# Graph kernel: the second node pass split, its g1 part into the first pass and its rest beside the two edge layers

**Profile.** The page is one execution under the profiler, slowest core; times in us unless marked ns, Lnnn a source line. Parts: engine busy times, 40 slices in busy tenths (PEclk is TensorE's granted clock), DMA queues, the critical chain, the costliest instruction groups (busy, mean ns, idle before and its releaser), DMA issues.

```text
span 4277.6 us, 38670 instructions
## 1 busy us (share of the span) xinstructions
PE 1869.9 (44%) x10654; PEld 1488.3 (35%) x10654; DVE 2700.2 (63%) x5055; ACT 1354.8 (32%) x2808; POOL 2672.8 (62%) x2705
## 2 busy tenths in 40 slices
PE   5700078888856641000000002461561688666663
PEld 2200056666634420000000001461451576565553
DVE  9959967887889965676753313683582475444442
ACT  0012255565533321111110001301311301887773
POOL 8877776400058876777757777657757100578787
PEclk9955588998867765555555556786786896666665
DMA  6567777766534434334332223523623411121221
GB/s 232 217 230 244 245 225 224 221 215 204 191 116 124 124 83 106 109 115 120 109 90 59 76 76 115 154 57 99 175 62 100 137 38 52 49 62 56 58 58 29
DMA packets 353879, 540.59 MB, mean 126 GB/s; under 512 B 207936, under 2 KB 220074, under 8 KB 353670
## 3 DMA queue, kind: packets, MB, share of 16 engines
q1 hardware_dynamic: 271910, 438.60, 31.8%
q0 software_dynamic: 81760, 99.52, 9.8%
HBM read 271.64 MB, written 270.30 MB: 127 GB/s over the span
## 4 chain that ended last, share of the span: by engine, by line
POOL 39%; DVE 18%; issue 17%; PE 12%; DMA 8%; ACT 4%; SPq 1%; POOLq 0%; DVEq 0%; ACTq 0%
POOL arena L1304 20%; POOL result L1299 8%; POOL work L1304 7%; POOL slot_rows L1299 4%; DMA work<-slot_rows 4%; DMA arena<-in_x 3%; PE banks L1824 3%; PE banks L1843 2%; PE banks L1852 2%; DVE arena L560 1%; DVE arena L546 1%; PE banks L1716 1%; DVE t_stat L551 1%; DVE t_stat L544 1%; PE banks L1810 1%
## 5 line engine op out<-in xcount | busy, mean ns | idle before, releaser
L1299 POOL DMA_INDIRECT result<-work,outi x392 | 476.0, 1214 | 430.9 <-DVE work L1007 309.7
L1304 POOL DMA_INDIRECT arena<-input_and_place_by_node,src_i x252 | 306.4, 1216 | 473.0 <-DVE arena L678 398.5
L1299 POOL DMA_INDIRECT slot_rows<-work,dsafe x392 | 387.9, 990 | 227.1 <-issue 151.0
L1304 POOL DMA_INDIRECT arena<-g_by_node_and_edge,m_idx x392 | 436.9, 1114 | 121.2 <-issue 119.2
L1304 POOL DMA_INDIRECT work<-in_x,dsafe x392 | 431.3, 1100 | 117.4 <-issue 62.2
L1304 POOL DMA_INDIRECT arena<-h_by_node_and_edge,m_idx x392 | 408.2, 1041 | 119.5 <-issue 119.2
L603 DVE SCALAR_TENSOR_TENSOR work<-work 128x1024 f32<-128x1024 f32 (+1 forms) x77 | 116.6, 1515 | 309.3 <-ACT work L1625 239.1
L1785 PE MATMUL banks<-last_run,carry 128*128 128x64 f32 x4 | 1.1, 362 | 578.7 <-DVE last_run L825 578.7
L1702 PE MATMUL banks<-ident,arena 128*128 128x128 f32 x392 | 70.4, 309 | 398.0 <-DMA arena<-in_x 397.2
L1810 PE MATMUL banks<-ident,work 128*128 128x128 f32 x520 | 106.1, 341 | 309.3 <-DMA work<-slot_rows 166.7
L859 DVE TENSOR_TENSOR work<-work,ends 128x896 f32<-128x896 f32 x28 | 46.7, 1669 | 307.5 <-DMA work<-h_by_node_and_edge 280.9
(11 more groups left out here) (329 smaller groups left out, 6407.5 us busy)
## 6 DMA issues: line engine op xcount, KB each, us to landing
slot_rows<-work SPq DMA_DIRECT2D x60, 832.0 KB, 7.9
work<-slot_rows SPq DMA_DIRECT2D x130, 384.0 KB, 3.3
arena<-in_x SPq DMA_DIRECT2D x96, 512.0 KB, 5.4
input_and_place_by_node<-arena SPq DMA_DIRECT2D x49, 528.0 KB, 2.7
arena<-input_and_place_by_node SPq DMA_DIRECT2D x49, 512.0 KB
g_by_node_and_edge<-arena SPq DMA_DIRECT2D x49, 512.0 KB, 2.7
h_by_node_and_edge<-arena SPq DMA_DIRECT2D x49, 512.0 KB, 2.7
arena<-x_of_destination SPq DMA_DIRECT2D x56, 448.0 KB, 4.2
```

Of the source, the lines that this page charges most:

```text
L1299: pool.indirect_dma_start(out=table[:, :], out_offset=bass.IndirectOffsetOnAxis(ap=idx, axis=0), in_=of, in_offset=None, bounds_check=boun ...
L1304: pool.indirect_dma_start(out=to, out_offset=None, in_=table[:, :], in_offset=bass.IndirectOffsetOnAxis(ap=idx, axis=0)).then_inc(signal, 16)
```

**Old kernel.**

| | us |
|---|---|
| median of 3 runs | 4274.05 |
| lowest, highest | 4269.33, 4275.37 |
| the profiled execution, its own time | 4279.36 |
| its span in the profile | 4277.6 |
| busy: PE, DVE, ACT, POOL | 1869.9, 2700.2, 1354.8, 2672.8 |
| first node pass, from VectorE's first waited-for block | 286 to 543 |
| second node pass | 543 to 1192 |
| first edge layer | 1195 to 1630 |
| second edge layer, to the gather of h_last | 1633 to 2219 |
| projections, scores, softmax, output of the edges | 2219 to 4278 |

**Computes.**

```python
h = jnp.maximum(_layernorm(x, axis=-1), 0.0)
x = x + _L0_gnn_ref(h, edge_index, L0_gnn_W1, L0_gnn_b1, L0_gnn_W2, L0_gnn_b2)
h = jnp.maximum(_layernorm(x, axis=-1), 0.0)
x = x + _L1_gnn_ref(h, edge_attr_64, src, dst, edge_type_32, L1_gnn_relation_weight, L1_gnn_res_w1, L1_gnn_res_w2)
return x
```

**Modification.**

- g1 is made in the first pass. ScalarE copies the 64 words of each normed row out of the pass's own buffer (`t_flat`), so that nothing is read back; `halves(b - 3)` follows block b of the first pass. In TensorE's program the g1 part stands alone.
- x1, norm, h and output are Q_STEPS = 52 steps. `beside_e` places 14 of them (one behind each second group of the first edge layer), `beside_d` places 38 behind the groups of the second (one or two a group). g1 and x are loaded again, into a ring of QX = 5 blocks, in which x1 is made in place by two instructions of 1024 columns where there were four of 512.
- The edges' transposes and products have one bank each instead of two.
- The first edge layer waits for g1 alone; `nodes_done` stands ahead of the projections, where the clearing and the loading of the relations' weights are now too.
- GpSimd's gathers by source wait for the last flat copy as well. SP stores x of the destinations in turns 7 + 5 (g - 12) / 2 of the pass.

```diff
+QX = 5
+Q_STEPS = NB + 3
+Q_EARLY = 14
...
+        def beside_e(g):
+
+            return range(g * Q_EARLY // GE, (g + 1) * Q_EARLY // GE)
+
+        def beside_d(g):
+
+            late = Q_STEPS - Q_EARLY
+            return range(Q_EARLY + g * late // GE, Q_EARLY + (g + 1) * late // GE)
...
             def t_rows(b):
                 st = t_stat[:, b % 2]
                 after(dve, t_out[b % 2], 16 * (b // 2))
+                after(dve, T["flat"], b - 1)
...
+            def q_x1(b):
+                x1 = qx[:, b % QX]
                 dve.wait_ge(q_in[b % 3], 32 * (b // 3 + 1) + (16 if b == NB - 1 else 0))
-                link(tt(x1, qg1[:, b % 2, at], qx[:, b % 3, at], ALU.add), Q["added"], n + 1)
-                tt(cols(x1), cols(x1), b2_over(CB // 2), ALU.add).then_inc(Q["x1"], 1)
+                link(tt(x1, qg1_in[:, b % 2], x1, ALU.add), Q["added"], b + 1)
+                tt(cols(x1), cols(x1), b2_over(CB), ALU.add).then_inc(Q["x1"], 1)
...
             def step_q(k):
-                if 3 <= k < NB + 3:
+                if k < NB:
+                    q_x1(k)
+                if 1 <= k <= NB:
+                    q_variance(k - 1)
+                    q_h_rows(k - 1)
+                if k >= 3:
                     q_result(k - 3)
-                if k < NB:
-                    q_x1(2 * k)
-                if 1 <= k <= NB:
-                    q_variance(k - 1)
-                if k < NB:
-                    q_x1(2 * k + 1)
-                if 1 <= k <= NB:
-                    q_h_rows(k - 1)
                 if k < NB:
                     q_centre(k)
...
             for g in range(GE):
                 step_e(g)
+                for k in beside_e(g):
+                    step_q(k)
...
             for g in range(GE):
                 step_d(g)
+                for k in beside_d(g):
+                    step_q(k)
...
             def load_q(b):
-                sp.wait_ge(t_out[b % 2], 16 * (b // 2 + 1))
-                after(sp, Q["turned"], 2 * (b - 2))
-                after(sp, Q["added"], 2 * (b - 2))
-                at = b * BROWS
-                load(cols(qh0[:, b % 3]), node_rows[at:at + BROWS, 0:D].rearrange("(p c) f -> p c f", c=CB), q_in[b % 3])
+                after(sp, Q["added"], b - 1)
+                after(sp, Q["out"], b - QX + 1)
+                load(qg1_in[:, b % 2], node_block(g1_t, b), q_in[b % 3])
...
             all_landed(pool, t_out, ROWS_STORED)
+            pool.wait_ge(T["flat"], NB)
             gather(last_row[:], node_rows, last_i[:, 0:1], placed)
...
+            def t_flat(b):
+
+                act.wait_ge(T["h"], 2 * (b + 1))
+                after(act, Q["turned"], 2 * (b - 2))
+                copy(cols(qh0[:, b % 3]), trows[:, b % 2, :, 0:D]).then_inc(T["flat"], 1)
...
+            for b in range(NB + 4):
+                step_t(b)
+                if b == 3:
+                    q_turned(0)
+                if b >= 3:
+                    halves(b - 3)
 
             def step_q(k):
-                if k == 0:
-                    q_turned(0)
-                    halves(0)
-                halves(k + 1)
-
-            over_nodes(step_t, step_q)
+
+                if 0 <= k - 2 < NB:
+                    for n in (2 * k - 4, 2 * k - 3):
+                        q_h_turned(n)
+                    for n in (2 * k - 4, 2 * k - 3):
+                        q_o_rows(n)
+                if 1 <= k <= NB:
+                    q_root(k - 1)
...
                 activation(dsq, dxc, ACT.Square).then_inc(S["square"], 1)
+                for k in beside_d(g):
+                    step_q(k)
+                    if k < NB:
+                        q_square(k)
                 act.wait_ge(S["var"], GE + g + 1)
                 activation(st[:, 3, :], st[:, 2, :], ACT.Sqrt).then_inc(S["std"], 1)
```

More of the change, by code:

```diff
@@ L326, in build @@
         consts, prep, prep_pe, prep_act = sem("pool_steps"), sem("prep_steps"), sem("prep_products"), sem("prep_roots")
-        T = sems("t", "steps centered square var std h")
+        T = sems("t", "steps centered square var std h flat")
         t_in, t_out = ring("t_x_loaded", 3), ring("t_rows_stored")
@@ L847, in _ @@
             all_landed(dve, d_h, EDGE_ROWS)
[L848 removed]
+            nodes_done(dve)
             oc = oe
+            oc.do(v.memset(rel_sb, 0.0))
+            at_step["zero"] = oc.n
             oc.did(v.memset(by_feature(pmat)[:, :, GT:SC], 0.0))
@@ L1448, in q_o_rows @@
                 after(act, Q["out"], b - 1)
-                copy(qlk[:, b % 2, at], bank(6 + n % 2)).then_inc(Q["os"], 1)
+                copy(qlk[:, b % 2, at], bank(4 + n % 2)).then_inc(Q["os"], 1)
             def q_root(b):
@@ L1498, in e_turned @@
                 after(act, S["h"], 2 * g + c - 1)
-                copy(eat[:, c * MM:c * MM + w], bank(c)[:, 0:w]).then_inc(S["at"], 1)
+                copy(eat[:, c * MM:c * MM + w], bank(0)[:, 0:w]).then_inc(S["at"], 1)
             def e_hidden(g, c):
@@ L1523, in _ @@
                 e_hidden(g, 1)
+                for k in beside_e(g):
+                    if k < NB:
+                        q_square(k)
             act.wait_ge(fix["pe"], 2)
-            copy(fix_t[0:D, :], bank(1)[0:D, 0:P]).then_inc(fix["act"], 1)
+            copy(fix_t[0:D, :], bank(0)[0:D, P:2 * P]).then_inc(fix["act"], 1)
             act.wait_ge(fix["pe"], 3)
@@ L1731, in q_residual @@
                     at = slice(k * P, (k + 1) * P)
-                    ins = matmul(bank(6 + n % 2)[:, at], qht[:, n % 2, at], res1_sb[:], start=True, stop=True)
+                    ins = matmul(bank(4 + n % 2)[:, at], qht[:, n % 2, at], res1_sb[:], start=True, stop=True)
                 ins.then_inc(Q["o"], 1)
             q_turn(0)
-            for n in range(QN + 6):
+            for n in range(QN + 1):
                 if n + 1 < QN:
@@ L1802, in _ @@
             relation_totals(0)
+            for k in range(Q_EARLY, Q_STEPS):
+                step_q(k)
+            pe.wait_ge(Q["os"], QN)
             carried(0, D, 1)
```

136 lines of the change are left out of this document (64 added, 72 removed).

**Estimate beforehand.** The second node pass, where nothing overlaps with the edges' gathers, then GpSimd's gathers in the edge layers, bound the kernel. 654 + 612 + 32 + 831 = 2129 against 2219.4, 90 us less: 4184 us, range 4119 to 4260.

**After the run.** Faster: a run takes 1.5% less time than it did.

The changed kernel takes 4209.7 us (median of 7 runs, 4197.0 to 4218.6) against 4273.7 before: ratio 0.9847, 95% interval 0.9831 to 0.9863, 64 us less. The forecast was 4184, 90 us less. The profiled execution took 4211.1 with a span of 4209.3.

What follows compares the result with a forecast made beforehand.

Steps and rivals of the forecast that it cites:

- The two bounds: Edge layers after the change: GpSimd's gathers set the first (612 us), VectorE the second, leading GpSimd by 766 to 620 us.
- First pass: Start to GpSimd's first source gather, g1 now included: 7.6 us a block from 295, 654 us in all.
- quick first pass: Rival, first pass: ScalarE and TensorE queues both full at 6.9 us a block, 34 us less, 4150 us; 14%.
- clock low: Rival, first pass: TensorE idles in every block and gets 1.2 GHz, 10.1 us a block, 123 us more, 4307; 7%.
- its 0.70: First pass: DMA's share in the old second node pass, 0.70, below which it was to stay with fewer pieces moved.
- First layer: First edge layer: all 392 source gathers, slowed 3.1 us per edge step and 1.7 per node step, 612 us.
- shut out: Rival, both edge layers: node steps' two-input VectorE instructions hold GpSimd fully, 7.4 us a step, 119 us more, 4303; 7%.
- Second layer: Second edge layer to h_last's gather: VectorE's 397 and 369 us of work, 31 of new waits, ends 20.5 and 13: 831.
- Four at 0.59 us and about 2 us of TensorE between them: Second edge layer: ScalarE's copies ahead of the root VectorE waits for, 4.4 us, or 5.4 with the edge square.
- exposed handoffs: Rival, second edge layer: ScalarE's chain costs VectorE 3.5 us in each node step, 103 us more, 4287; 10%.
- VectorE busy over 90%: Sign of being right, second edge layer: VectorE busy over 90% while GpSimd waits for slots of sum2.
- a sign of being wrong: One of the listed signs against the forecast: VectorE waiting more than 2 us for q_stat or for the output copies.

**Why the prediction came out as it did.**

- **The two bounds** were named rightly. GpSimd paces the first layer: its gathers come without a gap, more VectorE work leaves it alone (0 to 24 steps), and a shorter issue shortens it. VectorE paces the second: 12 to 14 us for each step, while GpSimd waits 172.9 us there for free buffers.
- **First pass, 654 against 645.** The period was put at 7.6 us with a quarter of the time at 1.2 GHz; it is 7.33 and the clock 0.98, in the nine blocks shown 1.00. The term was too large by 9 us, and it was that near by luck: the low clock, put at 0.8 us a block, did not come, and 0.4 us a block in which TensorE isn't busy had no place in the sum. Two fifths of the way to the 6.9 us of the "quick first pass" rival came about. The "clock low" rival did not: ScalarE's extra work left TensorE busy 92% of the stretch. DMA did not stay below its 0.70: it was 0.76, and 0.82 in the nine blocks.
- **First layer, 612 against 605.** A node step takes 0.8 us from the gathers, not 1.7: 11 us for the 14, where the sum had 24. The edge steps took 90 (87 in the sum), 4 less than with no node step, so the lengths with 0, 14, 20 and 24 steps rise by 14 us and fall again. The "shut out" rival needed 7.4 us a step, 104 us for 14; the difference of the two lengths, 598 and 605, is 7 us.
- By the Trainium skill ("SBUF — State Buffer", section "Who interferes with whom") a VectorE instruction with two SBUF inputs and a GpSimd instruction that reads SBUF contend, as for an exclusive lock. The trace agrees where a gather starts within such an instruction: it ends 0.8 us behind it (1.46 us beside L610, 2.17 beside L698, in place of 0.95). The other way round the measurement differs, and decides: L587 starts 0.02 us after a gather and keeps its 1.24 us. The price of 7.4 us a step supposes that every two-input instruction catches a gather for its whole length; 14 steps caught 18, by 0.6 us each.
- **Second layer, 831 against 865: here a step failed.** The work was right: 865.4 less 20.5, 13 and the 64.6 of waits leaves 767 against a forecast of 766. The waits were mis-sized. "Four at 0.59 us and about 2 us of TensorE between them" took the copies' waits for TensorE at half of a low-clock turn; they are 3.5 us. So the chain up to the root is some 1.5 us longer than I had it. The first steps of a group waited 1.0 us in the mean instead of 0.4, the second steps 2.9 to 3.25 instead of 2.0, and the 8.5 us at the layer's start, for gathered rows ahead of the copies in ScalarE's queue, were not in the sum. I had read in the earlier trace rows that the clock in an edge layer is 0.50 to 0.72, and didn't carry it into the handoffs. The "exposed handoffs" rival is this same mechanism at 134 us; it came to half of its price.
- "VectorE busy over 90%" was too high for the same reason: 755.5 of 865 is 87%. And a sign of being wrong came about: VectorE waited more than 2 us for q_stat, in 11 of the 36 steps.
- **The sum.** 9 and 7 us less in the first two stretches, 2 and 34 more in the next two, and 2 more behind: together the 22 by which the profiled execution (4211) missed its forecast (4189). The two terms that were too large hid 16 us of the one that was too small.

**What to carry to other kernels.**

A pass that no other work overlaps is best moved beside a stretch that another engine bounds; look for the room in that stretch first (gather time less VectorE time, per layer), for the split itself pays nothing: done alone it made the kernel 3.7% slower, about what its own root waits cost. When work of two streams shares an in-order queue, put the short instruction that someone waits for ahead of the copies that wait for others: one root moved ahead of four copies was worth 51 us here. And once the bound has moved, try again what was worthless before: the pauses cost nothing in the kernel before and 18 us of the first layer in this one.

**What the runs showed of the hardware.**

- TensorE was granted a clock of 0.98 over 359 us in which it was busy 92% of the time, in blocks of 7.33 us. The node steps in a pass of their own left it busy 38% and got 0.58; beside the edges it got 0.54 and 0.55. A turn of four tiles then took 1.08 us instead of 0.60, and such waits pile up in ScalarE's queue.
- A gather that starts within a two-input VectorE instruction ends 0.8 us behind it, and lasts up to 2.35 us in place of 0.95; one that starts just ahead lasts 0.95 and does not lengthen the instruction (1.22 to 1.24 us). In one case a gather started 0.04 us into an instruction (L620) and took its 0.95, and the instruction 1.30. Contiguous and strided rows do the same. What the stretching costs so hangs on how the starts fall: E was longest with 20 steps (612) and shorter with 24 (604), where the edge steps' share was 80 us in place of 91; without pauses, 20, 24 and 28 steps gave 590, 583 and 579.
